# Decoupled cross-attention: where the last row group of a tile is subtracted, exponentiated and summed

## The chip, the cores and the metric

One core of a Trainium2 chip runs the whole program. The metric is the device time of one execution in microseconds; three runs of the kernel before stand behind its median. A core has engines that run their own instruction queues in order and signal each other with semaphores: TensorE (PE, matrix products), the vector engine (DVE), the scalar engine (ACT, which alone has exponentials), GpSimd (POOL) and SyncE (SP), which here issues nearly all DMAs.

## The reference

An attention block of 16 batches with 256 rows of 320 channels, 20 heads of 16 channels. Each row attends to 77 text tokens and to 43 image tokens, with two separate softmaxes:

```python
q = hidden_states @ Wq;  k_text = text @ Wk;  ip_k = ip @ Wk_ip
probs    = softmax(q_h @ k_h.T * scale)                     # 77 tokens, per head
text_out = probs @ v_h
text_probs = softmax(q @ k_text.T * scale)                  # over all channels
sem = (text_probs @ text) @ ip.T * scale
ip_probs = softmax(q_h @ ip_k_h.T * scale + 0.5 * sem) * spatial_mask
out = (text_out + ip_probs @ ip_v_h) @ Wout + bout + residual
```

A softmax thus needs, per row, head and kind of token, the maximum of the logits and the sum of the exponentials.

## The kernel before

The 16 batches are worked on in 8 pairs (`j` = 0 to 7, 512 rows each, four tiles of 128 rows). Each pair passes through the kernel twice. In its first pass the logits are made with a row on each partition, only to find the maxima and the sums. In its second pass, one iteration later, the logits are made again, transposed, with maximum and logarithm of the sum taken off inside the product; their exponentials are the probabilities and go straight into the value products. So an iteration `j` holds the row work of pair `j` (`cur`), the column work of pair `j-1` (`old`), the output projection of pair `j-2` (`fin`) and the queries and text logits of pair `j+1` (`nxt`). "Pair 3" below means iteration 3. Iterations 2 to 5 are two turns of a hardware loop (`Fori`, L249), the others are written out.

An iteration has ten steps (`n` = 0 to 9, `N_PV`). Every engine has a function `iteration` that says, step by step, what it issues; the tables at the top of the file (`PAIR_AT`, `LAST_AT`, `QUERIES_AT`, ...) set the steps. Nothing is reordered behind that: an engine that waits holds everything behind it in its queue.

The 20 heads of a tile are five groups of four (`HG`). Groups 0 to 3 go two at a time, eight heads, through the two-bank PSUM tile `SQ2` in steps 0 to 7: TensorE makes the logits (`rows`, L447 and L451), the vector engine finds the negated maxima (`row_max`, L761 and L762), subtracts them into `row_exps` in SBUF (L777), the scalar engine takes one exponential over 960 elements in place (L632), and one step later the vector engine sums it (`row_sum`, L791 and L792). TensorE may fill `SQ2` again when the subtraction is done (`sq_sub`).

The last group, four heads, has the bank `LG` of its own and goes another way, in steps 2, 3, 4 and 6 (`LAST_AT`, tiles 0 to 3). TensorE makes its logits (`last_rows`, L475), the vector engine finds the maxima (`last_row_max`), and one step later the scalar engine reads LG with eight exponentials, one for each head and kind of token, each with the maximum as its bias and an accumulator that gives the sum (`last_exp`, L641). The results in `acc_exps` are never read; only the sums count. LG comes free with `sq_acc`, when the last of the eight is through.

At step 8 the scalar engine takes the logarithm of all sums (L729), and the vector engine splits maximum plus logarithm into three bf16 parts (`split_maxima`, L800 to L808), which TensorE transposes and a DMA lays beside the queries for the next iteration's second pass. Beside that the vector engine finds the text maxima (L837), scales the text probabilities (L845), takes queries apart (`q_remainder`, L814), copies values out of PSUM (`values_out`, L826) and adds the residual to the output (`output`, L833). SyncE issues, in this order, the output (which waits for `o_done` of L833), the residual, packed keys and queries, then the next `xT` (L323), then the rest.

## Time and profile before

| | |
|---|---|
| runs | median 537.25 us of 3 (534.06 to 540.24) |
| profiled execution, first to last instruction | 534.3 us |
| TensorE busy | 457.2 us (86%) |
| vector engine busy | 368.0 us (69%) |
| scalar engine busy | 308.9 us (58%) |
| GpSimd busy | 256.1 us (48%) |
| mean granted TensorE clock | 0.946 of full speed |

The profile holds one execution. The page gives the busy time of each engine over the whole span, which hides that the stages differ: up to 65 us are the start, iterations 0 to 7 follow, and from 490.5 us on the column work of pair 7 and its output remain. Views by stretch, by group of instructions, by wait and in order of time are read beside it. A wait names the instruction that ended it.

### The profile page before, as it was taken

What the parts mean: (1) busy time and instruction counts of PE and PEld (TensorE: products, weight loads), DVE (VectorE), ACT (ScalarE), POOL (GpSimd) and SP (SyncE); (2) the same over time, 40 slices, a digit from 0 to 9 for tenths busy, and PEclk for the clock granted to TensorE, in tenths of its full rate; (3) what the DMA queues carried; (4) which work ended last, traced back from release to release, by engine and by line L of the source; (5) the groups of instructions that cost most, each with busy time, mean ns of one, the idle gap of its engine ahead of it and who ended that gap; (6) DMA issues with size and microseconds to landing.
All of it is one profiled execution on the core that took longest, in us unless ns stands there. A gap on an engine that the chain in (4) does not pass through costs nothing. (4 is left out here: it accounts for less than half of the span.)

```text
span 534.3 us, 10342 instructions
## 1 busy us (share of the span) xinstructions
PE 457.2 (86%) x3440; PEld 282.7 (53%) x3440; DVE 368.0 (69%) x655; ACT 308.9 (58%) x977; POOL 256.1 (48%) x157
## 2 busy tenths in 40 slices
PE   4989976789989997899859986999899988875976
PEld 3658743544746563466436653556465745542534
DVE  0122379979988898489837987489668965896461
ACT  0333438558954894369715982479547953693350
POOL 6332320036775476347716493447744773375040
PEclk9999988899999999799979998899799978999898
DMA  8797204714273246304650358124731462110021
GB/s 320 237 205 166 93 5 98 153 45 147 64 144 90 101 104 139 103 7 153 123 147 21 124 98 163 59 96 103 128 119 61 125 105 58 57 64 9 1 98 50
DMA packets 48208, 55.91 MB, mean 105 GB/s; under 512 B 20990, under 2 KB 39774, under 8 KB 48142
## 3 DMA queue, kind: packets, MB, share of 16 engines
q1 hardware_dynamic: 48156, 55.23, 40.8%
q8 instruction: 30, 0.49, 0.4%
q14 instruction: 22, 0.18, 0.1%
HBM read 23.61 MB, written 5.24 MB: 54 GB/s over the span
## 5 line engine op out<-in xcount | busy, mean ns | idle before, releaser
L239 POOL TENSOR_TENSOR pt<-pt,mask_sb 120x1024 f32<-120x1024 f32 x70 | 165.1, 2361 | 98.5 <-ACT pt L626 98.5
L626 ACT ACTIVATE pt<-ST 120x512 f32<-120x512 f32 x160 | 89.9, 632 | 41.8 <-PE ST L498 41.6
L374 PE MATMUL PJ<-xT_sb,wq_sb 128*128 128x512 f32 (+1 forms) x144 | 73.3, 649 | 8.1 <-DMA xT_sb<-xT 8.1
L777 DVE TENSOR_TENSOR weights_exps<-SQ,m_neg 128x616 f32<-128x616 f32 (+1 forms) x128 | 78.2, 653 | 2.2
L641 ACT ACTIVATE weights_exps<-LG,m_neg 128x77 f32<-128x77 f32 (+1 forms) x256 | 75.7, 336 | 4.5 <-DVE m_neg L762 4.1
L632 ACT ACTIVATE weights_exps<-weights_exps 128x960 f32<-128x960 f32 x64 | 66.4, 1038 | 18.7 <-DVE weights_exps L777 18.5
L761 DVE TENSOR_REDUCE m_neg<-SQ 128x8 f32<-128x616 f32 x64 | 50.8, 794 | 29.1 <-PE SQ L451 26.5
L493 PE MATMUL ST<-sempack,cbs 128*120 128x512 bf16 x160 | 64.9, 406 | 5.7 <-DMA qpack<-mT_sb 5.7
L931 POOL TENSOR_TENSOR q_parts<-rest,q_parts 128x512 bf16<-128x512 f32 (+1 forms) x24 | 27.8, 1157 | 81.9 <-ACT q_parts L619 81.8
L498 PE MATMUL ST<-qpack,kpack 103*120 103x256 bf16 x320 | 64.1, 282 | 0.0
L514 PE MATMUL NU<-pt,v_sb 120*32 120x256 f32 x640 | 52.0, 397 | 11.9 <-POOL pt L239 8.7
L393 PE MATMUL PJ<-wv_sb,ctx_sb 128*77 128x320 f32 (+1 forms) x192 | 61.0, 464 | 0.0
L641 ACT ACTIVATION_READ_ACCUMULATOR weights_exps<-LG,m_neg 128x1 f32 x256 | 59.2, 232 | 0.0
L498 PEld LDWEIGHTS ST<-qpack,kpack 103*120 103x120 bf16 x320 | 44.6, 139 | 16.4 <-issue 3.9
L791 DVE TENSOR_REDUCE z_sum<-weights_exps 128x8 f32<-128x616 f32 x64 | 50.1, 783 | 0.4 <-ACT weights_exps L632 0.4
L447 PE MATMUL SQ<-kpack,qpack 96*128 96x120 bf16 x512 | 44.4, 220 | 6.8 <-DVE weights_exps L777 5.9
L361 PE MATMUL ST<-ctx_hs_ob,weights_exps 128*128 128x308 f32 (+3 forms) x192 | 43.6, 385 | 7.6 <-DMA weights_exps<-wk 7.6
L447 PEld LDWEIGHTS SQ<-kpack,qpack 96*128 96x128 bf16 x512 | 34.3, 100 | 28.6 <-issue 21.5
L614 ACT ACTIVATE q_parts<-PJ 128x512 bf16<-128x512 f32 (+1 forms) x24 | 14.4, 600 | 59.8 <-PE PJ L374 59.7
L374 PEld LDWEIGHTS PJ<-xT_sb,wq_sb 128*128 128x128 f32 (+1 forms) x144 | 25.3, 186 | 39.1 <-issue 29.7
L968 POOL TENSOR_TENSOR xr_sb<-xr_sb,bias_sb 128x320 f32<-128x320 f32 x32 | 33.0, 1044 | 24.2 <-DMA xr_sb<-xr 24.2
L393 PEld LDWEIGHTS PJ<-wv_sb,ctx_sb 128*77 128x77 f32 (+1 forms) x192 | 30.2, 163 | 25.1 <-issue 9.1
(71 smaller groups left out, 682.3 us busy)
## 6 DMA issues: line engine op xcount, KB each, us to landing
qpack<-q_parts SPq DMA_DIRECT2D x96, 128.0 KB, 4.5
xT_sb<-xT SPq DMA_DIRECT2D x8, 768.0 KB, 6.6
kpack<-k_parts SPq DMA_DIRECT2D x96, 60.0 KB, 3.7
xr_sb<-xr SPq DMA_DIRECT2D x8, 640.0 KB, 5.2
out<-ctx_hs_ob SPq DMA_DIRECT2D x8, 640.0 KB, 3.2
ctx_hs_ob<-ctxT SPq DMA_DIRECT2D x4, 960.0 KB, 5.4
ctx_sb<-ctxT SPq DMA_DIRECT2D x8, 480.0 KB, 3.7
qpack<-q_parts SPq DMA_DIRECT2D x48, 64.0 KB, 2.5
```

Source lines behind the costliest of these rows:

```text
L239: eng.tensor_tensor(pt[n % 2][:, :, :], pt[n % 2][:, :, :], mask_sb[0:TOK, :].unsqueeze(1).broadcast_to((TOK, HG, S)), ALU.mult).then_inc( ...
L374: mm = pe.matmul(PJ[1][0:nr, :], wq_sb[:, k, P * c:P * c + nr], xT_sb[:, k, :], start=(k == 0), stop=(k == 2))
L393: mm = pe.matmul(b[0:t1 - t0, 0:C], ctx_sb[q][:, k, t0:t1], wv_sb[:, k, 0 if i else 1, :], start=(k == 0), stop=(k == KC - 1))
L447: pe.matmul(b[:, LH * i:LH * i + TOK], qpack[q][0:R_QK, HG * g + i, P * t:P * (t + 1)], kpack[q][0:R_QK, HG * g + i, TOK * (t // 2):TOK * ...
L493: pe.matmul(ST[i][0:TOK, :].rearrange("p (h q) -> p h q", h=2), sel_t, sempack[q ^ 1][:, S * u:S * (u + 1)].unsqueeze(1).broadcast_to((P, ...
L498: mm = pe.matmul(ST[i][0:TOK, S * k:S * (k + 1)], kpack[q ^ 1][:, h, TOK * u:TOK * (u + 1)], qpack[q ^ 1][:, h, S * u:S * (u + 1)], start= ...
L514: mm = pe.matmul(NU[32 * i:32 * (i + 1), 0:S], v_sb[q ^ 1][u][:, e, HG * c + i, :], pt[n % 2][:, i, :], start=(e == 0), stop=(n in NUMS_AT ...
L626: act.activation(pt[n % 2][:, 2 * i:2 * i + 2, :].rearrange("p h q -> p (h q)"), ST[i][0:TOK, :], ACT.Exp).then_inc(exped, 1)
L632: act.activation(row_exps[r % 2][:, :, :], row_exps[r % 2][:, :, :], ACT.Exp).then_inc(sq_exp, 1)
L641: done = act.activation(acc_exps[:, i, t0:t1], LG[:, LH * i + t0:LH * i + t1], ACT.Exp, bias=m_neg[:, kind, at:at + 1], accum_out=z_sum[:, ...
L761: dve.tensor_reduce(m_neg[:, 0, at], b[:, :, 0:T], AX_X, ALU.max, negate=True)
L777: done = dve.tensor_tensor(row_exps[r % 2][:, :, t0:t1], b[:, :, t0:t1], m_neg[:, kind, at].unsqueeze(2).broadcast_to((P, 2 * HG, t1 - t0) ...
```

## The change

In step n, `last_row_max` now goes on after the maxima: the vector engine subtracts them from LG (two instructions, text and image tokens) into `acc_exps` in SBUF and then signals `last_sub`. In step n+1 the scalar engine takes one exponential over the 480 elements of `acc_exps` in place, and a new function `last_row_sum` on the vector engine sums them (two instructions), behind `row_sum` and `values_out` and ahead of the next `last_row_max`. TensorE fills LG again after `last_sub` and not after the exponentials. The output projection and the logarithm still wait for `sq_acc`, which the vector engine now signals.

```diff
--- before.py
+++ after.py
@@ -207,6 +207,7 @@
 
         sq_mm, sq_max, sq_sub, sq_exp = sem("sq_mm"), sem("sq_max"), sem("sq_sub"), sem("sq_exp")
         last_mm, last_max, g_mm = sem("last_mm"), sem("last_max"), sem("g_mm")
+        last_sub, last_exped = sem("last_sub"), sem("last_exped")
         sq_sum, sq_acc, ln_done = sem("sq_sum"), sem("sq_acc"), sem("ln_done")
         m_step, m_split, mT_mm, mT_done = sem("m_step"), sem("m_split"), sem("mT_mm"), sem("mT_done")
 
@@ -471,7 +472,7 @@
                     pe.wait_ge(d_qpack[2], D_PACK * (j + 1))
                 if fin and t == 0:
                     need(pe, o_done, TILES * (j - 2) + 2)
-                need(pe, sq_acc, TILES * j + t)
+                need(pe, last_sub, TILES * j + t)
                 logits(j, q, t, G - 1, LG).then_inc(last_mm, 1)
 
             def maxima_T(j):
@@ -633,14 +634,8 @@
 
             def last_exp(j, t):
 
-                need(act, last_max, TILES * j + t + 1)
-                need(act, sq_acc, TILES * j + t)
-                for i in range(HG):
-                    for kind, t0, t1 in ((0, 0, T), (1, T, TOK)):
-                        at = H * t + HG * (G - 1) + i
-                        done = act.activation(acc_exps[:, i, t0:t1], LG[:, LH * i + t0:LH * i + t1], ACT.Exp,
-                                              bias=m_neg[:, kind, at:at + 1], accum_out=z_sum[:, kind, at:at + 1])
-                done.then_inc(sq_acc, 1)
+                need(act, last_sub, TILES * j + t + 1)
+                act.activation(acc_exps[:, :, :], acc_exps[:, :, :], ACT.Exp).then_inc(last_exped, 1)
 
             def products_out(j, n):
 
@@ -780,7 +775,23 @@
 
             def last_row_max(j, t):
                 need(dve, last_mm, TILES * j + t + 1)
-                maxima(LG, heads(t, G - 1, G), last_max)
+                at = heads(t, G - 1, G)
+                maxima(LG, at, last_max)
+                need(dve, last_max, TILES * j + t + 1)
+                need(dve, sq_acc, TILES * j + t)
+                b = LG[:, :].rearrange("p (h t) -> p h t", t=LH)
+                for kind, t0, t1 in ((0, 0, T), (1, T, TOK)):
+                    done = dve.tensor_tensor(acc_exps[:, :, t0:t1], b[:, :, t0:t1],
+                                             m_neg[:, kind, at].unsqueeze(2).broadcast_to((P, HG, t1 - t0)), ALU.add)
+                done.then_inc(last_sub, 1)
+
+            def last_row_sum(j, t):
+                need(dve, last_exped, TILES * j + t + 1)
+                if t == 0:
+                    need(dve, ln_done, j)
+                at = heads(t, G - 1, G)
+                dve.tensor_reduce(z_sum[:, 0, at], acc_exps[:, :, 0:T], AX_X, ALU.add)
+                dve.tensor_reduce(z_sum[:, 1, at], acc_exps[:, :, T:TOK], AX_X, ALU.add).then_inc(sq_acc, 1)
 
             def row_sum(j, r):
                 t, k = divmod(r, 2)
@@ -899,6 +910,8 @@
                         sem_parts(j, q, old)
                     if cur and n in VALUES_AT:
                         values_out(j, q, VALUES_AT.index(n))
+                    if cur and n - 1 in LAST_AT:
+                        last_row_sum(j, LAST_AT.index(n - 1))
                     if cur and n in LAST_AT:
                         last_row_max(j, LAST_AT.index(n))
                     if fin and n == PT_AT:
```

On the vector engine, from step 3 into step 4 of pair 1 (`SQ` and `LG` are the logits, `m_neg` the negated maxima, `z_sum` the sums). Before:

```order
L777 TENSOR_TENSOR weights_exps<-SQ,m_neg 128x8x77
L777 TENSOR_TENSOR weights_exps<-SQ,m_neg 128x8x43
L791 TENSOR_REDUCE z_sum<-weights_exps 128x8
L792 TENSOR_REDUCE z_sum<-weights_exps 128x8
L761 TENSOR_REDUCE m_neg<-LG 128x4
L762 TENSOR_REDUCE m_neg<-LG 128x4
L761 TENSOR_REDUCE m_neg<-SQ 128x8
```

And now:

```order
L772 TENSOR_TENSOR weights_exps<-SQ,m_neg 128x8x77
L772 TENSOR_TENSOR weights_exps<-SQ,m_neg 128x8x43
L802 TENSOR_REDUCE z_sum<-weights_exps 128x8
L803 TENSOR_REDUCE z_sum<-weights_exps 128x8
L793 TENSOR_REDUCE z_sum<-weights_exps 128x4
L794 TENSOR_REDUCE z_sum<-weights_exps 128x4
L756 TENSOR_REDUCE m_neg<-LG 128x4
L757 TENSOR_REDUCE m_neg<-LG 128x4
L784 TENSOR_TENSOR weights_exps<-LG,m_neg 128x4x77
L784 TENSOR_TENSOR weights_exps<-LG,m_neg 128x4x43
L756 TENSOR_REDUCE m_neg<-SQ 128x8
```

The two sums of 128x4 (L793, L794) stand ahead of the maxima of LG, the two subtractions from LG (L784) behind them, and the next `row_max` behind those.

On the scalar engine, in step 3 of pair 1 (`pt<-ST` are the column exponentials). Before:

```order
L653 ACTIVATE ctx_hs_ob<-NU 128x256
L641 ACTIVATE weights_exps,z_sum<-LG,m_neg 128x77
L641 ACTIVATE weights_exps,z_sum<-LG,m_neg 128x43
L641 ACTIVATE weights_exps,z_sum<-LG,m_neg 128x77
L641 ACTIVATE weights_exps,z_sum<-LG,m_neg 128x43
L641 ACTIVATE weights_exps,z_sum<-LG,m_neg 128x77
L641 ACTIVATE weights_exps,z_sum<-LG,m_neg 128x43
L641 ACTIVATE weights_exps,z_sum<-LG,m_neg 128x77
L641 ACTIVATE weights_exps,z_sum<-LG,m_neg 128x43
L626 ACTIVATE pt<-ST 120x512 x2
L619 ACTIVATE q_parts<-rest 128x512
```

And now:

```order
L648 ACTIVATE ctx_hs_ob<-NU 128x256
L638 ACTIVATE weights_exps<-weights_exps 128x480
L627 ACTIVATE pt<-ST 120x512 x2
L620 ACTIVATE q_parts<-rest 128x512
L633 ACTIVATE weights_exps<-weights_exps 128x960
```

One exponential of 480 elements (L638) stands where eight with accumulators stood, still ahead of the column exponentials of the step.

## Rows read from the trace of the kernel before

**Rows 1.** Stretches by pair (`us`, busy us per engine with instructions, granted clock, DMA).
```profile
core 0: us, PE busy (x) PEld busy (x) DVE busy (x) ACT busy (x) POOL busy (x), PEclk, DMA share, GB/s
...
65.00:110.90 45.90, 33.56 (x244) 20.68 (x242) 39.07 (x76) 26.30 (x95) 6.40 (x7) 0.85 0.35 75
...
158.40:209.90 51.50, 48.30 (x407) 29.76 (x406) 43.83 (x80) 36.17 (x120) 31.69 (x19) 1.00 0.38 98
...
209.90:268.00 58.10, 51.03 (x406) 30.74 (x404) 44.00 (x80) 36.37 (x120) 31.76 (x19) 0.94 0.43 105
...
442.60:490.50 47.90, 37.84 (x295) 23.41 (x294) 39.83 (x71) 30.40 (x101) 26.97 (x14) 0.96 0.15 49
```

**Rows 2.** The same view, one stretch, steps 3 to 8 of pair 2.
```profile
176.00:204.00 28.00, 25.14 (x273) 16.27 (x274) 25.47 (x49) 25.36 (x101) 18.47 (x11) 1.00 0.40 106
```

**Rows 3.** Groups by shape, vector engine: shapes xcount | busy us, mean ns | idle before.
```profile
L761 DVE TENSOR_REDUCE m_neg<-LG 128x4 f32<-128x308 f32 x32 | 15.1, 471 | 7.5 <-PE LG L451 7.2
...
L762 DVE TENSOR_REDUCE m_neg<-LG 128x4 f32<-128x172 f32 x32 | 10.4, 326 | 0.0
```

**Rows 4.** Groups by shape, scalar engine, same columns.
```profile
L632 ACT ACTIVATE weights_exps<-weights_exps 128x960 f32<-128x960 f32 x64 | 66.4, 1038 | 18.7 <-DVE weights_exps L777 18.5
...
L641 ACT ACTIVATION_READ_ACCUMULATOR weights_exps<-LG,m_neg 128x1 f32 x256 | 59.2, 232 | 0.0
...
L641 ACT ACTIVATE weights_exps<-LG,m_neg 128x77 f32<-128x77 f32 x128 | 44.6, 349 | 4.5 <-DVE m_neg L762 4.1
...
L641 ACT ACTIVATE weights_exps<-LG,m_neg 128x43 f32<-128x43 f32 x128 | 41.4, 324 | 0.0
```

**Rows 5.** Timeline, vector engine, pair 2: start us, us, instruction [idle before <- releaser].
```profile
177.27 0.80 DVE L761 TENSOR_REDUCE m_neg<-SQ 128x8 f32<-128x616 f32 x1
...
178.53 1.22 DVE L777 TENSOR_TENSOR weights_exps<-SQ,m_neg 128x616 f32<-128x616 f32 x2
...
179.66 0.78 DVE L791 TENSOR_REDUCE z_sum<-weights_exps 128x8 f32<-128x616 f32 x1
...
180.78 0.48 DVE L833 TENSOR_TENSOR ctx_hs_ob<-PJ,xr_sb 128x320 f32<-128x320 f32 x1
...
181.18 0.47 DVE L761 TENSOR_REDUCE m_neg<-LG 128x4 f32<-128x308 f32 x1
...
181.81 0.79 DVE L761 TENSOR_REDUCE m_neg<-SQ 128x8 f32<-128x616 f32 x1
...
186.72 0.68 DVE L814 SCALAR_TENSOR_TENSOR rest<-PJ,q_parts 64x512 f32<-64x512 f32 x1 [0.70 <-ACT q_parts L614]
...
195.74 0.80 DVE L761 TENSOR_REDUCE m_neg<-SQ 128x8 f32<-128x616 f32 x1 [0.31 <-PE SQ L451]
...
200.04 0.18 DVE L842 RECIPROCAL l_rec<-l_den 128x4 f32<-128x4 f32 x1 [0.71 <-ACT l_exp L665]
```

**Rows 6.** Waits of TensorE: us in total, times, longest.
```profile
PE PJ L433 <- DVE v_sb L826: 14.7, 7, 2.9
...
PE LG L447 <- ACT weights_exps L641: 7.4, 4, 3.5
```

**Rows 7.** Timeline, TensorE, starts of pairs 2, 3, 4 and 5.
```profile
160.37 2.77 PE L374 MATMUL PJ<-xT_sb,wq_sb 128*128 128x512 f32 x6
...
215.53 5.49 PE L374 MATMUL PJ<-xT_sb,wq_sb 128*128 128x512 f32 x6 [3.52 <-DMA xT_sb<-xT]
...
273.06 3.44 PE L531 MATMUL LG<-wout_sb,ctx_hs_ob 128*128 128x320 f32 x6 [5.74 <-issue]
...
333.08 5.11 PE L374 MATMUL PJ<-xT_sb,wq_sb 128*128 128x512 f32 x6 [4.54 <-DMA xT_sb<-xT]
```

**Rows 8.** Timeline, SyncE's DMA issues in pair 2.
```profile
181.45 0.38 SPq L311 DMA_DIRECT2D out<-ctx_hs_ob  x1
...
209.47 0.41 SPq L323 DMA_DIRECT2D xT_sb<-xT  x1
```


## The prediction

> **What bounds the kernel now.** I read the stretches by pair first. Pair 2 is the undisturbed one: 51.50 us long, TensorE busy for 48.30 of them, the vector engine for 43.83, the scalar engine for 36.17 [rows 1]. Pair 3 issues the same work and takes 58.10, so something outside the engines' own work costs up to 6.6 us there. The stretch that decides is shorter than a pair: from 176 to 204 us, steps 3 to 8 of pair 2, in which all four tiles' last groups are handled, three engines are busy for practically the same time: TensorE 25.14, vector 25.47 and scalar 25.36 of 28.00 us [rows 2]. So in this stretch no engine has much to give. What the vector engine has free is 28.00 - 25.47 = 2.5 us, and I look for where: in the timeline it waits 0.70 us for the scalar engine's high part of a query, 0.31 for TensorE and 0.71 for the scalar engine's text exponentials, 1.7 together; the rest is gaps of a few tens of ns [rows 5].
>
> Who waits for whom on TensorE: 7.4 us in four waits for the LG bank, which the scalar engine holds until its eight exponentials are through, and 14.7 us in seven waits before the transpose of the text probabilities, which end with a copy on the vector engine [rows 6]. The second wait is the one that a later vector engine makes longer.
>
> The middle pairs have a second bound, the DMA issues. In pair 2 the output is issued at 181.45 us, when the vector engine has finished the fourth addition, and only 28.0 us later, at 209.47, does the same queue come to the load of xT [rows 8]; the queries of pair 3 then wait 3.52 us for it, and pair 5's 4.54 us [rows 7]. After the first wait the six query matmuls take 5.49 us, where pair 2's take 2.77: the clock fell to its lower level for them, 2.7 us more; after the second they take 5.11, 2.3 more. At the loop's back edge TensorE stands still for 5.74 us with nothing before it that the profile shows [rows 7].
>
> **What the change costs the vector engine.** Each tile adds two subtractions from LG (308 and 172 elements) and two sums of the same sizes. No row shows them, but rows of twice the size do: two subtractions of 616 and 344 take from 178.53 to 179.66, 1.13 us, the two sums from 179.66 to 180.78, 1.12 us [rows 5]. Two reductions of just the new sizes, the maxima of LG, take 181.18 to 181.81, 0.63 us by the starts [rows 5]. Half the elements, 0.63 against 1.12, so 1.02 ns an element and little beside. I take 0.63 for the subtractions and 0.63 for the sums. The subtractions also wait for the engine's own maxima: I put 0.12 on that, an estimate from the same wait in front of the large subtractions: the two large maxima take 1.26 from start to the first subtraction (177.27 to 178.53), the two sums of the same shape 1.12 [rows 5]; rounded down. Together 1.38 us a tile, 5.5 a pair, 44 for the kernel. Ends for this: 1.26 with the wait hidden, and 0.80 + 0.80 + 0.12 = 1.72 if instructions didn't overlap and each cost its whole mean, 471 and 326 ns [rows 3]. The starts are the nearer row, since they are what a busy queue sees.
>
> **What the scalar engine gets back.** Eight exponentials of 349 and 324 ns and eight accumulator reads of 232 a tile, 145 us busy in all [rows 4], give way to one exponential of 480 elements, about half of the 1038 ns that 960 take. Most of that is not on a path: what waited for it are the 7.4 us on LG [rows 6], and the 0.70 and 0.71 on the vector engine in pair 2 [rows 5]. The 7.4 I count at nothing. They lie in pairs 0, 1 and 7; in pair 0 the vector engine is busy for 39.07 of 45.90 us [rows 1] and after the wait TensorE would only wait for the next subtraction instead. The new wait of the single exponential for the subtractions has the column exponentials of the same step behind it. By my replay of pair 2 they come at most 2 us later than now, and the column logits that reuse their banks come later by as much, so this is put at nothing; without that cover it costs about 1 us a pair.
>
> **How it adds up by pair.** In pairs 1 to 6 the added 5.5 us fill the 1.7 us of waiting, and about 0.5 more is slack at the end of a pair, where TensorE is still busy when the vector engine is done: 3.3 on the path each, 19.8 for the six. Pair 0 has hardly a wait to fill: 5.1. Pair 7, where the vector engine is busy for 39.83 of 47.90 us [rows 1] without a query or text step to wait for: 4.5. Sum 29.4 us.
>
> Some comes back. The output's issue in pairs 2 and 4 moves by one tile's subtractions, about 0.75 us, so xT lands only that much later, while pairs 3 and 5 start 3.3 later: of the waits of 3.52 and 4.54 [rows 7] I expect 0.9 and 2.0 left, 5.2 returned. So short a wait should leave the clock at its upper level: 2.7 + 2.3 = 5.0 returned. Of the 5.74 at the back edge I count 1.2 as returned, half of the 2.4 by which TensorE reaches it later than the traffic of xT does. Against that the waits ahead of the text transpose, now about 2 us in six pairs (14.7 over 7) [rows 6], grow to about 3, and I count one more fall of the clock at the price of the row, 2.7. So 29.4 - 5.2 - 5.0 - 1.2 + 2.7 = 20.7. The profiled execution spans 534.3 us and would span 555.0; the median of the runs, 537.25, lies 3.0 above that span, and to it I add the same 20.7: **558 us**, 3.9% slower.
>
> On the clock a rule speaks against this change more strongly than that. Rows first: the one long wait in pair 3 was followed by matmuls at 1.2 GHz, and pair 2, with its mean granted clock of 1.00, had a wait of 2 us without a fall [rows 1, 7]. The Trainium skill, page "TensorE: Matmul & The Clock Gate", section "What's actually happening", says that the throttled state is the default and that activity releases it; by that, every pair whose TensorE now waits longer could fall. The trace agrees for waits of 3.5 us and over and shows nothing for those of 3 that I expect, so it is a rival below and not in the sum.
>
> **Rivals.** *The clock falls in every pair.* The granted clock of pairs 3 to 7 is already at or under 0.96 in two of the rows shown [rows 1]. Without the 5.0 returned, and with five falls of 2.7 in place of one: 29.4 - 6.4 + 13.5 = 36.5, so 574; with part of them already inside waits for the vector engine, 565 to 574. Chance 0.13.
>
> *The DMA queue sets the middle.* If pairs 3 to 5 start when xT lands and not when the vector engine is done, pairs 2 to 5 give only 0.75 each: 5.1 + 3.3 + 3.3 + 4.5 + 3.0 - 5.0 = 14.2, so 551. For it: the waits of pairs 3 and 5 are longer than what a pair grows by. Chance 0.15.
>
> *Nothing comes back.* All 44 us on the path, as if the vector engine had no wait to fill: 581. Against it: the 2.5 free us [rows 2]. Chance 0.05.
>
> *The additions fit.* The other side: over a whole pair the vector engine has 51.50 - 43.83 = 7.7 us free [rows 1], more than 5.5. If what it is late with in steps 3 to 8 is caught up in its slack in steps 0 and 1, with TensorE never waiting for it, then the scalar engine's relief is what remains: 7.4 on LG and 8 x 0.71 for the text exponentials, 13 less, 524. It decides from the point where the lag at the split of the maxima is under 0.5 us; the 1.7 us of waits that I find speak against it. Chance 0.05. *A draw of the two*, the additions hidden and the relief off the path, 537: 0.07. That the change does nothing is excluded by the order of instructions.
>
> **How the numbers follow.** Forecast 0.55. Slower by over 1% (about what runs of this kernel can tell from no change): 0.55 + 0.13 + 0.15 + 0.05 = 0.88; within 1% 0.07; faster 0.05. The range goes from 546, the queue's rival with the cheaper tile (0.12 x 4 a pair, 4 us in all, and 1 for the spread of the runs), to 572, the forecast with the dearer tile (0.34 x 4 x 8 = 11) and most of the clock's rival.
>
> **What would show it.** Right: vector engine at about 412 us busy (368 + 44), scalar engine under 190; the waits for LG gone; a pair like pair 2 at 54 to 55 us with a first wait of TensorE for the subtractions of step 5 of some 2 us; waits for xT under 2 us. Wrong: a pair 2 that stays near 51.5, vector waits as long as before, or the xT waits unchanged beside longer pairs.

## The result

The changed kernel takes 548.58 us in the median (543.17 to 548.90, four runs) beside 536.54 for the kernel before (534.06 to 540.24, four runs): ratio 1.0165, 95% interval 1.0112 to 1.0217, so 9 us or 12 us slower, by the ratio or by the medians. Forecast were 20.7 us. The profiled execution spans 546.7 us after 534.3, 12.4 more. A second trace of the same kernel (below) spans 546.0.

The profile page after, busy time by engine:

```profile
PE 467.1 (85%) x3440; PEld 293.4 (54%) x3440; DVE 405.7 (74%) x783; ACT 254.9 (47%) x497; POOL 258.0 (47%) x157
```

The vector engine gained 37.7 us and the scalar engine lost 54.0. TensorE, whose 3440 matmuls are the same, is busy for 9.9 us more: the mean granted clock went from 0.946 to 0.924.

The stretches by pair after, which answer to [rows 1] (length, busy us with instructions, granted clock, DMA); the third and the fifth row are pairs 4 and 7:

```profile
65.00:115.50 50.50, 35.27 (x239) 22.28 (x236) 44.32 (x91) 18.50 (x35) 6.38 (x6) 0.80 0.30 68
165.40:219.60 54.20, 49.98 (x406) 31.17 (x406) 48.14 (x96) 29.62 (x61) 31.86 (x19) 0.97 0.41 107
...
277.50:339.50 62.00, 52.99 (x406) 33.38 (x406) 48.41 (x96) 29.48 (x60) 31.83 (x19) 0.89 0.39 100
339.50:393.60 54.10, 49.97 (x406) 31.20 (x406) 48.14 (x96) 29.52 (x60) 31.88 (x18) 0.97 0.42 106
...
451.50:502.90 51.40, 42.50 (x293) 26.50 (x294) 45.90 (x90) 23.67 (x41) 29.32 (x16) 0.83 0.14 47
```

And of the kernel before the longest pair, pair 5, in the same view, cut like these at the transpose of the maxima that ends a pair:

```profile
325.90:387.60 61.70, 54.02 (x406) 32.24 (x406) 44.14 (x82) 36.41 (x120) 34.11 (x20) 0.89 0.46 108
```

All pairs so cut, in us, against the forecast's own terms (one clock fall of 2.7 was forecast without a pair):

| pair | before | after | grew | forecast |
|---|---|---|---|---|
| 0 | 45.3 | 50.5 | +5.2 | +5.1 |
| 1 | 47.5 | 49.9 | +2.4 | +3.3 |
| 2 | 51.5 | 54.2 | +2.7 | +3.3 |
| 3 | 58.1 | 57.9 | -0.2 | 3.3 - 2.6 - 2.7 = -2.0 |
| 4 | 58.5 | 62.0 | +3.5 | 3.3 - 1.2 = +2.1 |
| 5 | 61.7 | 54.1 | -7.6 | 3.3 - 2.5 - 2.3 = -1.5 |
| 6 | 54.5 | 57.9 | +3.4 | +3.3 |
| 7 | 47.8 | 51.4 | +3.6 | +4.5 |
| tail | 44.4 | 43.8 | -0.6 | 0 |

Pair 5 was the longest pair and is now as short as pair 2. That alone is 6 us of the 8.3 (20.7 - 12.4) by which the forecast is too high for the profiled span.

The vector engine in pair 2 after, whose tile price answers to [rows 5] (start us, us, instruction):

```profile
184.35 0.72 DVE L784 TENSOR_TENSOR weights_exps<-LG,m_neg 128x308 f32<-128x308 f32 x2
...
189.49 0.47 DVE L793 TENSOR_REDUCE z_sum<-weights_exps 128x4 f32<-128x308 f32 x1
189.87 0.32 DVE L794 TENSOR_REDUCE z_sum<-weights_exps 128x4 f32<-128x172 f32 x1
190.11 0.47 DVE L756 TENSOR_REDUCE m_neg<-LG 128x4 f32<-128x308 f32 x1
190.50 0.33 DVE L757 TENSOR_REDUCE m_neg<-LG 128x4 f32<-128x172 f32 x1
190.86 0.72 DVE L784 TENSOR_TENSOR weights_exps<-LG,m_neg 128x308 f32<-128x308 f32 x2
191.50 0.79 DVE L756 TENSOR_REDUCE m_neg<-SQ 128x8 f32<-128x616 f32 x1
```

The two sums take 0.62 us by their starts (189.49 to 190.11), the two subtractions 0.64 (190.86 to 191.50), and the maxima 0.75 (190.11 to 190.86), 0.12 more than the 0.63 of [rows 5]: the wait for them. That is the forecast's 1.38 a tile.

TensorE's waits after, beside [rows 6] (us in total, times, longest):

```profile
PE SQ L448 <- DVE weights_exps L772: 30.0, 19, 3.7
...
PE PJ L434 <- DVE v_sb L837: 5.1, 7, 3.4
PE PJ L375 <- DMA xT_sb<-xT: 3.9, 2, 2.0
PE LG L448 <- DVE weights_exps L784: 3.6, 2, 1.9
...
PE NU L515 <- POOL pt L240: 1.6, 2, 1.4
```

The same view before, of two waits that [rows 6] do not show:

```profile
PE NU L514 <- POOL pt L239: 8.7, 10, 1.6
...
PE SQ L447 <- DVE weights_exps L777: 5.9, 8, 3.1
```

The wait ahead of row logits grew from 5.9 to 30.0 us. Against it the waits for the text transpose fell from 14.7 to 5.1, for GpSimd's masks from 8.7 to 1.6, for xT from 8.1 to 3.9, for LG from 7.4 to 3.6; one more grew, for the scalar engine's copy ahead of the output projection, from 1.6 to 5.7. TensorE's idle time, span less busy, went from 77.1 to 79.6: nearly all that the vector engine makes TensorE wait is given back as other waits. The rest of the 12.4 us is the 9.9 us of busy time, the slower clock. One place where it comes from is pair 2 after, in order of time, behind the second of its waits:

```profile
200.12 0.38 PE L448 MATMUL SQ<-kpack,qpack 96*128 96x120 bf16 x4 [2.22 <-DVE weights_exps L772]
200.34 0.30 PE L452 MATMUL SQ<-cbs,sempack 128*128 128x172 bf16 x1
200.43 0.61 PE L448 MATMUL SQ<-kpack,qpack 96*128 96x120 bf16 x4
...
202.26 0.63 PE L499 MATMUL ST<-qpack,kpack 103*120 103x256 bf16 x2
202.69 1.77 PE L404 MATMUL PJ<-ctx_sb 128*77 128x43 f32 x16
204.28 0.39 PE L448 MATMUL LG<-kpack,qpack 96*128 96x120 bf16 x4
```

The first four matmuls take 0.38 us, the next four of the same shape 0.61, those at 204.28 again 0.39: between them the clock was at its lower level, 1.2 GHz (a granted clock of 0.50 of full speed from 200.5 to 203.8 us).

### The profile page after: what moved, and what is told of

Its sections match the earlier page's. It is cut to its first block and busy times, and to the rows that moved or that the text cites. A ratio compares the mean times of both kernels' runs of the same rounds, so it can differ in the third digit from the quotient of the medians.

```text
span 546.7 us, 9997 instructions
## 1 busy us (share of the span) xinstructions
PE 467.1 (85%) x3440; PEld 293.4 (54%) x3440; DVE 405.7 (74%) x783; ACT 254.9 (47%) x497; POOL 258.0 (47%) x157
## 5 line engine op out<-in xcount | busy, mean ns | idle before, releaser
L627 ACT ACTIVATE pt<-ST 120x512 f32<-120x512 f32 x160 | 87.4, 593 | 51.8 <-PE ST L499 51.5
L633 ACT ACTIVATE weights_exps<-weights_exps 128x960 f32<-128x960 f32 x64 | 64.4, 1006 | 41.0 <-DVE weights_exps L772 40.9
L375 PE MATMUL PJ<-xT_sb,wq_sb 128*128 128x512 f32 (+1 forms) x144 | 71.1, 632 | 3.9 <-DMA xT_sb<-xT 3.9
L448 PE MATMUL SQ<-kpack,qpack 96*128 96x120 bf16 x512 | 47.9, 231 | 30.9 <-DVE weights_exps L772 30.0
L494 PE MATMUL ST<-sempack,cbs 128*120 128x512 bf16 x160 | 67.8, 424 | 5.7 <-DMA qpack<-mT_sb 5.7
L756 DVE TENSOR_REDUCE m_neg<-SQ 128x8 f32<-128x616 f32 x64 | 50.7, 792 | 23.0 <-PE SQ L452 20.3
L499 PE MATMUL ST<-qpack,kpack 103*120 103x256 bf16 x320 | 66.6, 292 | 0.0
L448 PEld LDWEIGHTS SQ<-kpack,qpack 96*128 96x128 bf16 x512 | 36.8, 105 | 55.1 <-DVE weights_exps L772 39.0
L499 PEld LDWEIGHTS ST<-qpack,kpack 103*120 103x120 bf16 x320 | 46.7, 146 | 17.3 <-issue 5.6
L981 POOL TENSOR_TENSOR xr_sb<-xr_sb,bias_sb 128x320 f32<-128x320 f32 x32 | 34.1, 1076 | 24.3 <-DMA xr_sb<-xr 24.3
L375 PEld LDWEIGHTS PJ<-xT_sb,wq_sb 128*128 128x128 f32 (+1 forms) x144 | 24.8, 183 | 34.5 <-issue 29.4
L362 PEld LDWEIGHTS ST<-ctx_hs_ob,weights_exps 128*128 128x128 f32 (+1 forms) x192 | 32.0, 181 | 18.5 <-issue 10.3
L532 PE MATMUL LG<-wout_sb,ctx_hs_ob 128*128 128x320 f32 x90 | 30.2, 475 | 12.2 <-issue 5.9
```

Source lines behind the costliest of these rows:

```text
L362: mm = pe.matmul(ps[:, :, :, t0:t1], w[:, k, P * c:P * c + nr], cg[:, :, k, :, :], start=(k == 0), stop=(k == KC - 1), skip_group_check=True)
L375: mm = pe.matmul(PJ[1][0:nr, :], wq_sb[:, k, P * c:P * c + nr], xT_sb[:, k, :], start=(k == 0), stop=(k == 2))
L448: pe.matmul(b[:, LH * i:LH * i + TOK], qpack[q][0:R_QK, HG * g + i, P * t:P * (t + 1)], kpack[q][0:R_QK, HG * g + i, TOK * (t // 2):TOK * ...
L494: pe.matmul(ST[i][0:TOK, :].rearrange("p (h q) -> p h q", h=2), sel_t, sempack[q ^ 1][:, S * u:S * (u + 1)].unsqueeze(1).broadcast_to((P, ...
L499: mm = pe.matmul(ST[i][0:TOK, S * k:S * (k + 1)], kpack[q ^ 1][:, h, TOK * u:TOK * (u + 1)], qpack[q ^ 1][:, h, S * u:S * (u + 1)], start= ...
L627: act.activation(pt[n % 2][:, 2 * i:2 * i + 2, :].rearrange("p h q -> p (h q)"), ST[i][0:TOK, :], ACT.Exp).then_inc(exped, 1)
```

## The experiments

All are compared with the kernel before, on the chip that they ran on (medians 536 to 538 us). The last three columns are of each one's profiled execution; the product of TensorE's busy time and the mean granted clock is what the matmuls would take at full speed. Three of these executions lie well off their run's median: the load alone's is its shortest (543.3 us), that of the change with two moves its longest (555.1), and that without the mask is long (541.2).

| run | median us | ratio, 95% interval | PE busy | clock | product |
|---|---|---|---|---|---|
| before (first trace) | 536.5 | | 457.2 | 0.946 | 432.5 |
| the change (first trace) | 548.6 | 1.0165, 1.0112 to 1.0217 | 467.1 | 0.924 | 431.6 |
| relief alone | 530.9 | 0.9863, 0.9795 to 0.9931 | 451.5 | 0.954 | 430.7 |
| load alone | 551.5 | 1.0285, 1.0193 to 1.0377 | 462.2 | 0.935 | 432.2 |
| no mask in step 7 | 537.6 | 0.9979, 0.9933 to 1.0025 | 460.2 | 0.935 | 430.3 |
| before, xT earlier | 532.7 | 0.9895, 0.9833 to 0.9958 | 455.5 | 0.950 | 432.7 |
| the change again | 548.0 | 1.0174, 1.0117 to 1.0231 | 469.6 | 0.918 | 431.1 |
| before, small xT | 528.9 | 0.9838, 0.9776 to 0.9900 | 454.5 | 0.953 | 433.1 |
| the change, small xT | 544.4 | 1.0103, 1.0067 to 1.0139 | 466.7 | 0.923 | 430.8 |
| the change, xT earlier | 544.1 | 1.0105, 1.0061 to 1.0148 | 466.1 | 0.923 | 430.2 |
| before, two moves | 544.6 | 1.0173, 1.0071 to 1.0274 | 460.9 | 0.939 | 432.8 |
| the change, two moves | 551.7 | 1.0265, 1.0177 to 1.0354 | 471.0 | 0.919 | 432.8 |
| the change, twice the load | 577.8 | 1.0767, 1.0679 to 1.0855 | 474.7 | 0.913 | 433.4 |
| the change, columns first | 549.5 | 1.0232, 1.0191 to 1.0274 | 473.6 | 0.918 | 434.8 |

The product lies between 430 and 435 in all fourteen, a spread of 1%: where TensorE is busy longer in these kernels, it is the clock.

**The scalar engine's relief alone.** One exponential of 480 elements that reads LG takes the place of the eight; nothing is added to the vector engine. It leaves out the subtraction and the sums of the last group.

```diff
-                for i in range(HG):
-                    for kind, t0, t1 in ((0, 0, T), (1, T, TOK)):
...
-                done.then_inc(sq_acc, 1)
+                b = LG[:, :].rearrange("p (h t) -> p h t", t=LH)
+                act.activation(acc_exps[:, :, :], b[:, :, 0:TOK], ACT.Exp, scale=0.03125).then_inc(sq_acc, 1)
```

> The last groups' eight exponentials become one of 480 elements that reads LG directly, a step later as before; nothing is added on the vector engine. The kernel leaves out the subtraction and the sums of the last group (its sums are set to 1 once). Theory A (the vector engine's queue ends steps 3 to 8, the scalar engine is mostly off the path): TensorE's waits for LG go from 7.4 us to under 1, the vector engine's waits of 0.70 and 0.71 us a pair for the scalar engine go, pair 2 goes from 51.5 to 50 to 51 us, the kernel to 0.98 to 0.99 of before (525 to 531 us). Theory B (three engines end these steps together, and the scalar engine's 145 us were as much on the path): 0.95 or less, 510 us. Theory C (the differences are phases of the clock and of DMAs): 0.99 to 1.01 with other pairs falling to the lower clock.

Measured: ratio 0.9863, some 7 us less. TensorE's waits:

```profile
PE PJ L375 <- DMA xT_sb<-xT: 17.3, 3, 6.2
...
PE PJ L434 <- DVE v_sb L824: 8.0, 7, 2.9
```

The relief shortens the wait for the text transpose from 14.7 to 8.0 us, which the forecast had not credited to it, and the wait for xT grows from 8.1 to 17.3 in exchange: a shorter pair catches up with SyncE's queue. TensorE's idle time is the same as before in sum (77.1 to 76.9 us), and its busy time is 5.7 us less. So what the relief gains in this trace it gains at the clock. That the change contains the same relief, unaltered, is argued and not shown, since there the subtraction and not an exponential frees LG.

**The vector engine's load alone.** The kernel before, with four reductions of a constant tile for each tile at the places of the new instructions.

```diff
             def last_row_max(j, t):
...
+                dve.tensor_reduce(sum_copy[:, 0, :], wv_sb[:, :, 0, 0:T], AX_X, ALU.add)
+                dve.tensor_reduce(sum_copy[:, 1, :], wv_sb[:, :, 0, T:TOK], AX_X, ALU.add)
+
+            def last_row_sum(j, t):
+                dve.tensor_reduce(sum_copy[:, 2, :], wv_sb[:, :, 0, 0:T], AX_X, ALU.add)
+                dve.tensor_reduce(sum_copy[:, 3, :], wv_sb[:, :, 0, T:TOK], AX_X, ALU.add)
```

> The kernel before, and four more reductions a tile on the vector engine in the places of the change's subtractions and sums (308, 172, 308, 172 elements of a constant tile, their results unused): 1.26 us a tile, no new wait on anyone; the scalar engine keeps its eight exponentials. Theory A: 40 us more busy on the vector engine; pair 0 grows by 5, pairs 1 to 7 by 3 to 4 each before the xT waits give some back; slower than before by 2.5 to 4%, and slower than the changed kernel by what the relief is worth, 5 to 9 us: 550 to 558 us. Theory B (the relief is worth as much as the load): 565 us or more. Theory C: the same as the changed kernel, 545 to 549.

Measured: ratio 1.0285, 15 us more (10 to 20 by the interval), where the forecast has 20.7 for the load after what comes back. Relief and load together, -7 and +15, give 8, and the change measures 9 by its ratio. This fits a sum of the two, but the four runs of the load alone lie between 543.3 and 558.3 us, so it is known to some 5 us only. Here the wait for the text transpose grows, as the forecast had it, but from 14.7 to 18.4 us in seven waits, 0.5 each and not 1.

**No mask beside the text scaling.** In both kernels the vector engine scales the text probabilities near a pair's end while GpSimd applies the mask of step 7. The scaling in pair 1 and the mask beside it, before:

```profile
147.51 2.36 POOL L239 TENSOR_TENSOR pt<-pt,mask_sb 120x1024 f32<-120x1024 f32 x1
...
148.70 1.50 DVE L845 TENSOR_TENSOR l_exp<-l_exp,l_rec 128x308 f32<-128x308 f32 x1
```

And after:

```profile
154.34 2.37 POOL L240 TENSOR_TENSOR pt<-pt,mask_sb 120x1024 f32<-120x1024 f32 x1 [0.85 <-ACT pt L627]
...
156.65 0.48 DVE L856 TENSOR_TENSOR l_exp<-l_exp,l_rec 128x308 f32<-128x308 f32 x1
```

Begun in the middle of the mask, the scaling takes 1.50 us and ends at 150.20, 0.33 after the mask; begun at the mask's end, it takes 0.48. The means over the eight are 1249 and 505 ns. The Trainium skill, page "SBUF — State Buffer", section "SBUF: two separate sides", says that a vector instruction with two SBUF inputs and a GpSimd instruction that reads SBUF exclude each other: the one that starts first has the shared port for its whole duration. The rows agree: 1.50 beside the mask, 0.48 without it. The end comes 0.33 us after the mask's, less than the 0.48 of a whole scaling; the rows do not show why. The experiment cuts the mask of step 7 to 16 columns and so leaves out the rest of it.

```diff
+            cols = 16 if n == 7 and not mask_on_vector(j) else S
-            eng.tensor_tensor(pt[n % 2][:, :, :], pt[n % 2][:, :, :],
+            eng.tensor_tensor(pt[n % 2][:, :, 0:cols], pt[n % 2][:, :, 0:cols],
```

> The kernel before, where GpSimd's product with the mask in step 7 covers 16 of 256 columns (the other columns of that step's probabilities stay unmasked). It tests why the vector engine's scaling of the text probabilities takes 1.50 us in pairs 1 to 6 of the kernel before and 0.48 to 0.61 after the change. Theory A (the vector engine's product of two SBUF tiles is held while GpSimd's product runs, and ends 0.33 us after it): 0.48 us in every pair, the wait before the text transpose falls from 2.0 to about 1.0 us, some 6 us less in all and no fall of the clock behind that wait: 0.98 to 0.99, 525 to 531 us. Rival (the scaling is slow for another reason, its operands or the scalar engine's exponentials just before): it stays at 1.5 us and the time at 534 to 538.

Measured: the scaling takes 0.48 us in every pair, so the hold is shown. The text transpose's wait falls from 14.7 to 9.4, and the time does not move (0.9979, the interval holds 1): the wait for xT is 12.4 us where it was 8.1, and the one for the scalar engine's copy ahead of the output projection 6.3 where it was 1.6. The expected gain of 1 to 2% did not come. In this trace, which is one of the longer executions, what the middle pairs save at their end is waited for again elsewhere, at their start above all.

**xT issued earlier.**

```diff
+                        if c == 1 and more:
+                            need(sp, q_mm, 3 * (j + 2))
+                            sp.dma_start(xT_sb[:], xT[j + 2]...).then_inc(d_xT, 16)
                         if c == 2:
-                            if more:
-                                need(sp, q_mm, 3 * (j + 2))
-                                sp.dma_start(xT_sb[:], xT[j + 2]...).then_inc(d_xT, 16)
                             if cur:
```

> The kernel before with one DMA moved: xT for the pair after next is issued ahead of the second pack of keys and queries instead of behind it, about 11 us earlier. Theory A (the middle pairs' period is set by SyncE's chain from the output to xT): the waits of 3.52 and 4.54 us and the two falls of the clock behind them (2.7 and 2.3) go, pairs 3 and 5 come to 52 to 55 us: 0.975 to 0.985, 523 to 529 us. Rival (the wait was hidden behind the later packs anyway, or the packs come late for it): new waits of TensorE for packed keys or queries, and 0.99 to 1.01.

Measured on the kernel before: ratio 0.9895, less than expected. The waits for xT are gone, and the next transfer of the queue, the packed maxima, is late in their place (5.7 us in three waits before):

```profile
PE ST L493 <- DMA qpack<-mT_sb: 14.3, 6, 3.9
```

It is still the one version here, of those that compute everything, that beats both kernels.

> The changed kernel with xT issued ahead of the second pack. In the trace of the change only 3.9 us in two waits are left for xT, so if waits are what the earlier issue gives back, it gains 2 to 4 us: ratio 1.008 to 1.013. Rival: it gains as on the kernel before, 1%, since it is the order in SyncE's queue and not the wait that counts: ratio 1.003 to 1.008.

Measured on the changed kernel: 1.0105 after 1.0174, 4.0 us less by the medians, within what was expected from its smaller xT waits. The interval, 1.0061 to 1.0148, reaches into the rival's range.

**The change again.**

> The changed kernel once more, for a second trace. In the first one iteration 5 became 7.64 us shorter than before and returned half of what the others had gained. If that is how this kernel runs, the ratio stays at 1.012 to 1.022 and iteration 5 is again near 54 us. Rival: that trace was one of several ways in which clock and transfers can fall, and the forecast's 1.6 us for iteration 5 is nearer: then another trace shows iteration 5 at 58 to 61 us, and single runs reach 553 us.

Measured: ratio 1.0174, and pair 5 is again short. SyncE's issues of the packed maxima that end pairs 4 and 5:

```profile
339.65 0.82 SPq L327 DMA_DIRECT2D qpack<-mT_sb  x1
...
393.80 0.83 SPq L327 DMA_DIRECT2D qpack<-mT_sb  x1
```

54.15 us apart, where the first trace has 54.1. For pair 5 the rival, that this was one of several ways for a trace to fall, is out. Other pairs do fall differently. By the same issues pair 1 takes 52.4 us (49.9 in the first trace), pair 2 55.6 (54.1), pair 3 54.1 (58.0) and pair 6 59.2 (57.9); the spans still agree, 546.0 and 546.7.

**A small xT.** Both kernels, with only 64 of 512 columns of xT loaded in each iteration; the rest of the load is left out.

```diff
-                                sp.dma_start(xT_sb[:], xT[j + 2].rearrange("c p q -> p c q")).then_inc(d_xT, 16)
+                                sp.dma_start(xT_sb[:, :, 0:64], xT[j + 2, :, :, 0:64].rearrange("c p q -> p c q")).then_inc(d_xT, 16)
```

> The kernel before, with the xT load of each iteration cut to 64 of its 512 columns (leaves out the loading of the rest; the matmuls stay). It is half of a pair of runs with the next one. If the 8.1 us of waits for xT and the clock falls behind them are what iterations 3 and 5 lose, they fall to 52 to 54 us and the time to 524 to 529 us, ratio 0.976 to 0.985. Rival: the chain of DMA issues holds the iterations anyway, and another transfer of it, the packed maxima (mT_sb), takes the place of xT as in the run with xT issued earlier: 531 to 534 us, ratio 0.99.

> The changed kernel with the same small xT load. If the change costs less than forecast because waits for xT were there to be filled, then without them the difference to the run before it is the full one, 18 to 23 us. Rival: the smaller cost has another reason (the scalar engine's relief, worth 6 us when run alone, adds to the vector engine's load, 14.5 us when run alone): then the difference stays at 8 to 13 us.

Measured: the kernel before gains 9.3 us, the changed one 3.7. The difference between the two is 15.5 us, and 9.8 with the whole load in the same set of runs. So 5.7 us of the change's cost are hidden by time that the kernel before loses to the load of xT. This is the forecast's step (it had 5.2 of waits and 5.0 of clock), and it isn't enough for 18 us or more. The test is not complete: the kernel before still waits 6.0 us in three places for its small xT, the changed one no longer. And not all of the gain is a wait for xT: TensorE's stand at the loop's back edge goes from 5.7 to 2.1 us in the kernel before and from 5.9 to 4.1 in the changed one. Both theories hold a part.

**Two moves.** xT earlier, and the packed maxima issued by the scalar engine behind its copy, on both kernels.

```diff
-                            if cur:
-                                need(sp, mT_done, j + 1)
-                                sp.dma_start(qpack[q][R_MAX:R_ALL, :, :], mT_sb[:, :]).then_inc(d_mrow, 16)
...
                     act.activation(mT_sb[:, :], ...).then_inc(mT_done, 1)
+                    need(act, mT_done, j + 1)
+                    act.dma_start(qpack[q][R_MAX:R_ALL, :, :], mT_sb[:, :]).then_inc(d_mrow, 16)
```

> The kernel before with xT issued ahead of the second pack, and the packed maxima (mT_sb) issued by the scalar engine right behind its copy, so that neither stands behind SyncE's packs. With xT moved alone, 14.3 us of waits for mT_sb in six pairs took the place of xT's 8.1. If the wait is for the place in SyncE's queue, most of it goes: 522 to 527 us, ratio 0.975 to 0.983. Rival: it is the transfer's own way through busy DMA engines that is waited for, and a new place of issue saves only some tenths of a us a pair: 530 to 533 us, ratio 0.99.

> The changed kernel with the same two moves. If waits for transfers hide part of the change's cost, the difference to the run before is larger than the 9.8 to 12.0 us of the unmoved kernels and near the 15.5 us seen with the small xT load: 537 to 543 us, ratio 1.005. Rival: the moves are worth the same on both kernels: difference 9 to 12 us.

Measured: 544.6 and 551.7, both slower, 12 and 8 us by the medians above the kernels with xT moved alone. Neither expectation held. The first of the two in pair 2, SyncE's queue and then the scalar engine's:

```profile
219.44 5.37 SPq L285 DMA_DIRECT2D kpack<-k_parts  x6
```

```profile
220.57 0.79 ACTq L736 DMA_DIRECT2D qpack<-mT_sb  x1
```

The order before was the other way round: SyncE issued the maxima at 209.95 and the third pack's keys from 211.36. There SyncE's place in the queue kept the third pack behind the maxima, and over the kernel with xT moved alone SyncE waited 20.4 us in five places for them. Now the pack's first transfers go out ahead, and TensorE waits 20.1 us in seven places for the maxima, where it had waited 14.3 in six. That the order is the cause, and not the scalar engine's own queue, no run here separates. The difference between these two kernels, 7.0 us, says little on the change.

**Twice the load.** The changed kernel with the four constant reductions on top.

> The changed kernel with four more reductions of a constant tile per tile on the vector engine, two behind the subtractions and two behind the sums: the same 1.26 us a tile, some 40 us in all, a second time. If the first load was cheap because it filled the vector engine's waits (1.7 to 2.3 us a pair), these are used up and the second comes at nearly its whole price: 30 to 40 us more than the change, 578 to 588 us, ratio 1.075 to 1.095. Rival: the first was cheap because waits of TensorE elsewhere shrink in exchange; then the second costs as little, 12 to 18 us, 560 to 566 us.

Measured: 577.8 us. Its busy times:

```profile
PE 474.7 (82%) x3440; PEld 298.0 (52%) x3440; DVE 437.5 (76%) x911; ACT 255.4 (44%) x497; POOL 257.3 (45%) x157
```

The first 37.7 us of vector work cost 12 us; another 31.8 cost 29. TensorE's idle time grew by 2.5 us with the first (77.1 to 79.6) and by 21.3 with the second (to 575.6 - 474.7 = 100.9); its busy time by 9.9 and 7.6. What the first load filled is used up, and the second comes at nearly its whole price, as expected (30 to 40 us). The two are not quite alike: the 12 us contain the scalar engine's relief, and without the 7 us of it the first load costs some 19.

**Columns first.** The changed kernel, TensorE's column logits ahead of the row logits from step 4 on.

```diff
+                    if old and n >= 4:
+                        columns(j, q, n)
                     if cur and n in PAIR_AT:
                         rows(j, q, PAIR_AT.index(n))
...
-                    if old:
+                    if old and n < 4:
                         columns(j, q, n)
```

> The changed kernel, with TensorE's column logits put ahead of the row logits from step 4 on. In the trace of the change TensorE waits 30 us in 19 places for the subtractions ahead of row logits, and its busy time grew by 9.9 us while the mean granted clock went from 0.946 to 0.924. If these waits, and the slower clock behind them, are what the change costs, 0.86 us of column work in front of each takes some 12 us of the waits away and part of the lost clock with them: 538 to 543 us, ratio 1.00 to 1.01, clock 0.93 or more, PE busy under 465. Rival: the row logits then reach the vector engine later by the same 0.86 us wherever TensorE did not wait, the vector engine's chain is as long as before or longer, and the time stays at 546 to 552.

Measured: 549.5 us, no gain. TensorE's waits:

```profile
PE PJ L434 <- DVE v_sb L839: 17.1, 7, 2.7
PE SQ L448 <- DVE weights_exps L774: 13.8, 11, 3.1
PE ST L494 <- ACT pt L629: 8.1, 8, 1.9
```

The wait ahead of row logits halves, 30.0 to 13.8, and the one for the text transpose grows by 12, 5.1 to 17.1. The vector engine in turn waits 30.4 us for row logits, after 20.3. TensorE's idle time falls by 4.0 us in sum, and its busy time grows by 6.5. This fits a pair that is set by the vector engine's chain: where TensorE stands while it waits for it can be chosen, and little is gained. My theory, that filling the waits gives back time and clock, fell.

## Why the forecast was right, and where not

Right: the sign, the tile's price of 1.38 us, and that added vector work lengthens the pairs while transfers give part of it back. In pair 2 the two waits for the subtractions are 0.59 and 2.22 us, in steps 5 and 6; the forecast had the 2 us in step 5. The pair is 54.2 us long, with 54 to 55 forecast, and pair 0 grew by 5.2 with 5.1 forecast. Both agreements are partly luck: in each 1.7 us of the growth is TensorE's busy time at a lower granted clock (1.00 to 0.97 and 0.85 to 0.80), which the forecast had not put there.

Three steps failed. The scalar engine's relief, put at nothing as mostly off the path, is worth 7 us when run alone; the load, 20.7 after what comes back, is worth 15. What pair 5 returns was put at 4.8 us and measures 10.2. And the clock was to give back 2.3 us and cost 9.9, while TensorE's idle time, forecast to grow by 23.0, grew by 2.5. These are three ways to divide the same miss, by experiment, by pair and by busy and idle time, and do not add up with each other.

The rival with the DMA queue came nearest in number, 551, and not by its mechanism. It has pairs 2 to 5 start when xT lands and grow by 0.75 us each; they grew by 2.7, -0.2, 3.5 and -7.6, and the waits for xT fell from 8.1 to 3.9 us.

**The pair's growth, 3.3 us.** Pairs 1 and 2 grew by 2.4 and 2.7. In pair 2 the vector engine is busy for 48.14 us after 43.83, 4.3 more and not 5.5. Of each tile's 1.38 us, 1.26 are busy time; and the text scaling, and with it the wait of the transpose, came out from under GpSimd's mask, 1249 to 505 ns in the mean and 1.0 us in an undisturbed pair. Where the scaling falls beside the mask is a matter of phase (in pairs 1 to 6 it takes about 1.0 us with the relief alone and 1.29 with the load alone), and the forecast had not worked it out. It had the transpose's wait grow from 2 us to 3; it fell to 0.7 in the mean. With 2.6 in place of 3.3 six times and 3.6 in place of 4.5 in pair 7, the 29.4 become 24.3.

**What comes back.** Forecast were 5.2 + 5.0 + 1.2, less a clock fall of 2.7: 8.7. Measured against pairs that all grow by 2.6, pair 3 returned 2.8, pair 4 lost 0.9, pair 5 returned 10.2, pair 6 lost 0.8, and the tail returned 0.6: 11.9. This division is the first trace's; in the second pairs 1 and 2 grow by 4.9 and 4.1 us and pair 3 shrinks by 4.0, while pair 5 and the sum agree. The mis-sized term in both is pair 5's. The forecast left 2.0 of its 4.54 us for xT; none is left. From the output's issue to the pair's end the changed kernel takes 31.3 us in pair 4 (308.24 to 339.5) and the kernel before 27.9 (298.0 to 325.9), while SyncE comes from the output to xT in 27.6 and 26.9. All that the pair gains lies behind the output's issue, and xT has so much more time. And pair 5 before had a second loss which the forecast had not read, at its end:

```profile
377.31 0.66 PE L433 MATMUL PJ<-cfs,l_exp 128*77 128x128 f32 x4 [1.96 <-DVE v_sb L826]
...
379.26 0.63 PE L493 MATMUL ST<-sempack,cbs 128*120 128x512 bf16 x1
...
382.96 3.60 PE L393 MATMUL PJ<-wv_sb,ctx_sb 128*77 128x320 f32 x8
```

The same in pair 5 after:

```profile
385.78 0.66 PE L434 MATMUL PJ<-cfs,l_exp 128*77 128x128 f32 x4 [0.24 <-DVE v_sb L837]
...
387.42 0.38 PE L494 MATMUL ST<-sempack,cbs 128*120 128x512 bf16 x1
...
389.39 2.38 PE L394 MATMUL PJ<-wv_sb,ctx_sb 128*77 128x320 f32 x8
```

The wait of 1.96 us is now 0.24, and no fall of the clock follows: 3.60 us for the values are 2.38. The 1.2 at the back edge did not come (5.74 to 5.9). So 24.3 - 11.9 = 12.4, the span's growth.

**The clock.** The forecast had it give back 2.3 us (2.7 - 5.0); it cost 9.9. And the forecast had TensorE idle for 23.0 us more (29.4 - 5.2 - 1.2); it was 2.5. These two misses, -20.5 and +12.2, make the 8.3, and they belong together: TensorE waits in other places than before, no longer in all, and more matmuls run at the lower level. In pair 7 the granted clock went from 0.96 to 0.83 and TensorE's busy time from 37.68 to 42.50 us, while its idle time fell. That was the mechanism of the rival with a fall in every pair. I had held it down by pair 2, whose wait of 2 us brought no fall; the rows above show one behind 2.22 us and, in the kernel before, one behind 1.96. The Trainium skill, page "TensorE: Matmul & The Clock Gate", section "What's actually happening", has the lower level as the default that activity lifts. By that, every stretch with more waiting is a candidate. The traces agree in part: the mean granted clock is lowest, 0.913, where TensorE idles most (100.9 us, twice the load), but the idle time alone does not order them, with 0.954 at 76.9 us (relief alone) and 0.918 at 75.6 (columns first). That the places of the waits decide is argued; no run here sets them on purpose and brings the clock back.

**Of the signs to look for** the scalar engine's under 190 us missed: it is 254.9. The group rows of the eight exponentials [rows 4] sum to 145 us, but they overlap. By their starts, eight take

```profile
181.93 0.33 ACT L641 ACTIVATE weights_exps<-LG,m_neg 128x77 f32<-128x77 f32 x1
...
184.14 0.24 ACT L641 ACTIVATION_READ_ACCUMULATOR weights_exps<-LG,m_neg 128x1 f32 x1
```

2.45 us, 78 for 32 tiles, and the new exponential takes 19.3 of it back:

```profile
L638 ACT ACTIVATE weights_exps<-weights_exps 128x480 f32<-128x480 f32 x32 | 19.3, 603 | 40.0 <-DVE weights_exps L784 39.5
```

No term of the sum rested on it. The vector engine's 405.7 us, with 412 forecast, lack the waits for its own maxima, which are not busy time (32 x 0.12 = 3.8), and what the text scaling lost, 8 x 0.74 = 6. Against that the split of the maxima takes 31.3 us in the eight pairs, from its first start to its last end, after 27.2. In pair 2 one of its instructions is long in both kernels, each time beside GpSimd's last mask (205.29 to 207.64 before, 215.21 to 217.60 after). Before:

```profile
205.16 0.24 DVE L806 CAST m_parts<-z_ln 128x160 bf16<-128x160 f32 x1
205.44 2.38 DVE L808 TENSOR_TENSOR m_parts<-z_ln,m_parts 128x160 bf16<-128x160 f32 x1
```

And after:

```profile
215.43 2.27 DVE L817 CAST m_parts<-z_ln 128x160 bf16<-128x160 f32 x1
217.74 0.33 DVE L819 TENSOR_TENSOR m_parts<-z_ln,m_parts 128x160 bf16<-128x160 f32 x1
```

Read like the scaling, some 2 us of the vector engine's busy time in such a pair are a hold and not work; no run here takes this mask away.

What stays open is why one wait of 2 us is followed by the lower clock and another isn't. The kernel before has the same wait in pair 2, of the same length as pair 5's 1.96, and runs on at the upper level:

```profile
202.28 0.66 PE L433 MATMUL PJ<-cfs,l_exp 128*77 128x128 f32 x4 [1.97 <-DVE v_sb L826]
...
203.93 0.38 PE L493 MATMUL ST<-sempack,cbs 128*120 128x512 bf16 x1
...
205.90 2.38 PE L393 MATMUL PJ<-wv_sb,ctx_sb 128*77 128x320 f32 x8
```

No run here tells the two apart. Nor is it shown why the loop's back edge costs what it costs; that it falls to 2.1 us with the small xT says only that the load of xT has a part in it.

## What to carry to other kernels

Price added work on the engine that sets the chain by what it fills, pair by pair, and read every pair: a stretch that is already late for another reason (a transfer, a slow clock) takes in much of the load, and the longest one before need not be the longest after. Price what the change takes away with the same care as what it adds. Then split the forecast into TensorE's idle time and its busy time over the granted clock: waits can move between places at little net cost, while what runs at the lower clock behind them does cost. Before a DMA is taken out of a queue in which the queue waits for it, ask what that wait was holding back.

## What was not expected of the hardware

An fp32 vector instruction on two SBUF operands, 128x308, took 1.50 us beside a GpSimd multiplication of 120x1024 and 0.48 without it, and ended 0.33 us after that one. Transfers of 120 KB from the scalar engine's queue, in pair 2 issued 1.1 us behind the first of a run of small packs (220.57 and 219.44), cost 20.1 us in seven waits; from SyncE's queue and ahead of the packs, 14.3 in six. TensorE's busy time for the same 3440 matmuls ranged from 451.5 to 474.7 us, and its product with the mean granted clock only from 430 to 435.
